# Sorting pass of a graph network: one-hots of the next chunk made group by group instead of a chunk at once

## What was changed

The one-hots of the next chunk are made in seven pieces, one behind the ranking of each group, instead of all in group 3. They are stored by group: within a group the four tiles' values lie side by side, where they lay 26 tiles wide. A small table of numbers in that layout is made once. TensorE and the pick on VectorE read the new layout, and TensorE waits for the one-hots group by group instead of once a chunk.

```diff
@@ -486,6 +486,21 @@
     c.mark(k.nc.vector.tensor_tensor(k.hi_hot[b][:], k.iota_b[:, 0:HI, :], bc(k.hi_b[:, cols], 1, HI), ALU.is_equal))
 
 
+def group_hot(k, b, g, rows):
+
+    m = min(G, T - g * G)
+    of = (k.lo_hot if rows == P else k.hi_hot)[b]
+    return of[:].rearrange("p l t -> p (l t)")[:, g * G * rows:(g * G + m) * rows].rearrange("p (l t) -> p l t", t=m)
+
+
+def group_onehots(k, c, n, b, g):
+
+    m = min(G, T - g * G)
+    cols = bass.ds(n * T + g * G, m)
+    c.mark(k.nc.vector.tensor_tensor(group_hot(k, b, g, P), k.iota_g[:, :, 0:m], bc(k.lo_b[:, cols], 1, P), ALU.is_equal))
+    c.mark(k.nc.vector.tensor_tensor(group_hot(k, b, g, HI), k.iota_g[:, 0:HI, 0:m], bc(k.hi_b[:, cols], 1, HI), ALU.is_equal))
+
+
 def sort(k):
 
 
@@ -494,6 +509,7 @@
     nc = k.nc
     with ExitStack() as ctx:
         tile, bank, sem = helpers(k, ctx)
+        k.iota_g = tile("iota_g", [P, P, G], BF16)
         lo_away = [tile(f"lo_away{b}", [P, G * P], BF16) for b in range(2)]
         lo_hot_t = [tile(f"lo_hot_t{b}", [P, G * P], BF16) for b in range(2)]
         dst_hot = [tile(f"dst_hot{b}", [P, G * P], BF16) for b in range(2)]
@@ -549,7 +565,7 @@
         with nc.Block() as block:
             @block.sync
             def _(sp):
-                sp.wait_ge(s_set, 1)
+                sp.wait_ge(s_set, 2)
 
                 def body(i):
                     for b in range(2):
@@ -620,7 +636,6 @@
                     for b in range(2):
                         n = 2 * i + b
                         pe.wait_ge(s_fields[b], 16 * (i + 1))
-                        pe.wait_ge(s_hot, 2 * n + 2)
                         for g in range(GROUPS):
                             q = n * GROUPS + g
                             m = size(g)
@@ -632,9 +647,9 @@
                             wait(pe, s_dst_hot, q)
                             nc.tensor.matmul(p_dst[:, 0:m * P], k.select[:, TO, :], rows, start=True, stop=True).then_inc(s_dst, 1)
                             pe.wait_ge(s_table, q + 1)
+                            pe.wait_ge(s_hot, 2 * q + 2)
                             for j in range(m):
-                                t = g * G + j
-                                last = nc.tensor.matmul(p_place[:, 0:HI], k.lo_hot[b][:, :, t], k.hi_hot[b][:, :, t],
+                                last = nc.tensor.matmul(p_place[:, 0:HI], group_hot(k, b, g, P)[:, :, j], group_hot(k, b, g, HI)[:, :, j],
                                                         start=False, stop=True, skip_group_check=True)
                             last.then_inc(s_placed, 1)
 
@@ -659,7 +674,7 @@
 
             @block.scalar
             def _(act):
-                act.wait_ge(s_set, 4)
+                act.wait_ge(s_set, 5)
 
                 def lo_one_hot(q, b, g):
 
@@ -745,20 +760,23 @@
             def _(dve):
                 v = nc.vector
                 c = Chain(dve, s_dve, 2 * 2 * GROUPS)
-                hot = Chain(dve, s_hot, 4)
+                hot = Chain(dve, s_hot, 4 * GROUPS)
+                v.tensor_copy(k.iota_g[:], k.iota_b[:, :, 0:G]).then_inc(s_set, 1)
                 v.memset(zero_q[:], 0.0).then_inc(s_set, 1)
                 for b in range(2):
                     v.memset(rec[b][:, :, GATE + 1:H0], 0.0).then_inc(s_set, 1)
+                dve.wait_ge(s_set, 1)
                 hot.begin(0)
-                onehots(k, hot, bass.ds(0, T), 0)
+                for g in range(GROUPS):
+                    group_onehots(k, hot, 0, 0, g)
                 v.tensor_copy(k.table[1][:, 1, :], k.table[0][:, 1, :]).then_inc(s_set, 1)
-                dve.wait_ge(s_set, 4)
+                dve.wait_ge(s_set, 5)
                 for b in range(2):
                     v.tensor_tensor(table_rest[b][:, 1, :], k.table[b][:, 1, :], upper(k.table[b])[:, 1, :], ALU.subtract).then_inc(s_set, 1)
-                dve.wait_ge(s_set, 6)
+                dve.wait_ge(s_set, 7)
                 for b in range(2):
                     v.tensor_tensor(table_low[b][:, 1, :], table_rest[b][:, 1, :], upper(table_rest[b])[:, 1, :], ALU.subtract).then_inc(s_set, 1)
-                dve.wait_ge(s_set, 8)
+                dve.wait_ge(s_set, 9)
 
                 def pick(q, b, g, gb):
 
@@ -766,7 +784,7 @@
                     dve.wait_ge(s_look, q + 1)
                     v.tensor_tensor(
                         picked[:, 0:n, :, :], p_look[gb][:, 0:n * 2 * HI].rearrange("p (g a h) -> p g a h", a=2, h=HI),
-                        bc(k.hi_hot[b][:, :, g * G:g * G + n].rearrange("p h t -> p t h"), 2, 2), ALU.mult).then_inc(s_picked, 1)
+                        bc(group_hot(k, b, g, HI).rearrange("p h t -> p t h"), 2, 2), ALU.mult).then_inc(s_picked, 1)
 
                 def summed(q, n, i, b, g):
                     dve.wait_ge(s_picked, q + 1)
@@ -826,10 +844,8 @@
                             last.then_inc(s_ranked, 1)
                             if older:
                                 summed(older[0] * GROUPS + older[3], *older)
-                            if g == 3 and not at_end(i, b):
-                                wait(dve, s_look, n * GROUPS)
-                                onehots(k, hot, bass.ds(n * T + T, T), 1 - b)
-                                hot.wait()
+                            if not at_end(i, b):
+                                group_onehots(k, hot, n + 1, 1 - b, g)
                             if older:
                                 c.wait()
                                 placed(*older)
```

## The program it belongs to

```python
edge_index = jnp.stack([src, dst])
h = jnp.maximum(_layernorm(x, axis=-1), 0.0)
x = x + _L0_gnn_ref(edge_index, edge_type_2, h, ...)       # sigmoid gate of the head, segment_sum of gate * tail
h = jnp.maximum(_layernorm(x, axis=-1), 0.0)
x = x + _L1_gnn_ref(h, edge_index, edge_attr_32, ...)      # segment softmax over row, segment_sum of alpha * msg
return x

# in both layers the sums go by the source node:
aggr_emb = jax.ops.segment_sum(neighbor_emb, edge_index[0], num_segments=N_ENTITIES)
```

## Baseline

| | |
|---|---|
| time, median of 3 runs (lowest to highest) | 7056.29 us (7017.6 to 7067.39) |
| the profiled execution's own time, its span | 7014.26 us, 7012.5 us |
| granted TensorE clock, mean | 0.521 |
| busy: TensorE matmul | 2920.4 us (42%) |
| busy: VectorE | 3985.6 us (57%) |
| busy: ScalarE | 2791.6 us (40%) |
| busy: GpSimd | 3343.5 us (48%) |
| GpSimd, the scatters of the sorting pass (L587) | 1612 instructions, 1624.3 us |
| sorting pass, first to last one-hots of a chunk | 14.9 to 3540.1 us |

### Its profile

The page is one execution under the profiler, slowest core; times in us unless marked ns, Lnnn a source line. Parts: engine busy times, 40 slices in busy tenths (PEclk is TensorE's granted clock), DMA queues, the critical chain, the costliest instruction groups (busy, mean ns, idle before and its releaser), DMA issues. The chain is left out here.

```text
span 7012.5 us, 76735 instructions
## 1 busy us (share of the span) xinstructions
PE 2920.4 (42%) x21444; PEld 1841.5 (26%) x21445; DVE 3985.6 (57%) x8183; ACT 2791.6 (40%) x5478; POOL 3343.5 (48%) x3386
## 2 busy tenths in 40 slices
PE   7644444444444444444435775222222222222224
PEld 6422222222222222222215773011111111111113
DVE  9755555555555555555536772556555556555553
ACT  3333333333333333333321223455555555555542
POOL 0344444444444444444443004666666666666651
PEclk8555555555555555555556765555555555555555
DMA  4111111111111111111116643333333333333320
GB/s 67 49 49 48 57 50 50 50 48 48 55 51 50 49 49 48 48 57 50 50 36 132 125 87 80 97 94 103 103 103 105 102 101 106 101 96 111 96 69 16
DMA packets 669066, 505.11 MB, mean 72 GB/s; under 512 B 566237, under 2 KB 583005, under 8 KB 668868
## 3 DMA queue, kind: packets, MB, share of 16 engines
q1 hardware_dynamic: 550868, 246.86, 14.5%
q0 software_dynamic: 108640, 196.86, 9.6%
q10 hardware_dynamic: 9360, 59.56, 2.2%
HBM read 289.86 MB, written 213.16 MB: 72 GB/s over the span
## 5 line engine op out<-in xcount | busy, mean ns | idle before, releaser
L587 POOL DMA_INDIRECT records<-rec,place x1612 | 1624.3, 1008 | 2042.9 <-ACTq L725 1310.3
L1298 POOL DMA_INDIRECT got_a<-kv_table,idx_a x1612 | 1558.0, 966 | 882.2 <-issue 490.0
L822 DVE SCALAR_TENSOR_TENSOR same_before<-p_src,src_f,before 128x128 bf16<-128x128 f32 x1612 | 774.9, 535 | 0.0
L807 DVE TENSOR_TENSOR table_rest<-table 128x49 f32<-128x49 f32 x434 | 94.6, 218 | 1142.6 <-ACT table L671 905.3
L671 ACT COPY table<-p_place 128x49 f32<-128x49 f32 x434 | 90.7, 209 | 1514.5 <-issue 1376.0
L637 PE MATMUL p_place<-hi_hot,lo_hot 128*128 128x49 bf16 x1612 | 232.6, 275 | 1061.4 <-ACT table L671 910.4
L674 ACT ACTIVATE lo_away<-p_lo,minus_number 128x512 bf16<-128x512 f32 x434 | 285.4, 658 | 671.8 <-remote 359.5
L615 PE MATMUL p_h<-window,dst_hot 128*128 128x64 bf16 x4836 | 332.5, 240 | 483.2 <-ACT h_gated L693 387.3
L1314 PE MATMUL p_a<-ident,flat_attr 128*128 128x128 f32 x434 | 123.5, 433 | 948.5 <-issue 786.3
L637 PEld LDWEIGHTS p_place<-hi_hot,lo_hot 128*128 128x128 bf16 x1612 | 144.6, 155 | 1402.0 <-ACT table L671 957.3
L1433 DVE TENSOR_TENSOR relu<-relu,soft 128x896 f32<-128x896 f32 x62 | 68.1, 1098 | 760.4 <-issue 399.1
(11 more groups left out here) (358 smaller groups left out, 8948.8 us busy)
## 6 DMA issues: line engine op xcount, KB each, us to landing
sums<-packed_a ACTq DMA_DIRECT2D x62, 936.0 KB
q_starts<-zero_q SPq DMA_DIRECT2D x62, 884.0 KB
rec_r<-records SPq DMA_DIRECT2D x124, 442.0 KB
qin<-q_starts SPq DMA_DIRECT2D x62, 884.0 KB
attr_a<-records SPq DMA_DIRECT2D x62, 442.0 KB
records<-rec,place POOLq DMA_INDIRECT x1612
got_a<-kv_table,idx_a POOLq DMA_INDIRECT x1612
stage<-in_edge_attr SPq DMA_DIRECT2D x61, 416.0 KB
```

What stands on the lines that cost most here:

```text
L587: nc.gpsimd.indirect_dma_start(k.records, bass.IndirectOffsetOnAxis(ap=place[b][:, t:t + 1], axis=0), rec[b][:, t, :], None).then_inc(s_se ...
L822: last = v.scalar_tensor_tensor(same_before[:, first:first + j + 1, :].rearrange("p g e -> p (g e)"), p_src[:, 0:(j + 1) * P], k.src_f[:, ...
L1298: nc.gpsimd.indirect_dma_start(got[b][:, t, :], None, k.kv_table, bass.IndirectOffsetOnAxis(ap=idx[b][:, t:t + 1], axis=0)).then_inc(s_got ...
```

## On the chip

Change in run time: +1.6%.

The changed kernel takes 7164.44 us (median of 10 runs, 7111.22 to 7195.52) where the kernel before takes 7049.49 us in the same comparison (7017.6 to 7067.39): 1.0162 times as long, 95% interval 1.0127 to 1.0196, about 115 us. The profiled execution is longer by 144 us (span 7156.6 us).

A forecast was written before the change was run, and what follows sets the result against it. Prediction: scatter issue (some 34 us), then groups 6, 0 and 1 (about 20 us) set a chunk's 56 us. Terms 1.4 - 0.6 - 0.4 = 0.4 us over 61 chunks add about 25 us to 7056; forecast 7075 us, range 6980 to 7190.

The forecast's parts named there:

- Per-group one-hots cost 0.68 us: Sorting pass, VectorE: one-hots of a 708-element group cost 0.68 us, the short group 0.5, a chunk 4.6 instead of 2.7.
- 1.4 us of them stay in the stretch from the last scatter to the next records: Groups 6, 0 and 1: one-hots add 1.9 us, VectorE's wait in group 0 absorbs about 0.5, 1.4 per chunk stays.
- faster picks give 0.4 us back: VectorE's picks in the sorting pass: perhaps 0.2 us saved on each 822 ns pick, 0.4 us in the chunk's sum.
- The held scatter is a loss of 1.26 us: GpSimd's scatter stretch: a scatter takes 2.22 us beside the long one-hots, neighbours 0.96; half of 1.26 returns, 0.6 per chunk.
- ScalarE's next copy starts only when the last scatter is out: Sorting pass, first stretch: 26 scatters, some 34 us, hold back ScalarE's next table copy, which follows 20.05 us of idle time.
- The sum, 25 us: Sorting pass: 1.4 - 0.6 - 0.4 = 0.4 us slower per chunk over 61 chunks, about 25 us.
- One way to slower: Longer program makes VectorE stop early in the scatter stretch; slower by 2.5 us a chunk, 7210 us; slower overall 0.33.
- The other way, one-hots at half rate: One-hots on runs of four elements cost twice in groups 0 and 1; 2.5 us a chunk, 7210 us; slower overall 0.33.

## Looking back

### Why the prediction was right in direction and too small

The main cause of the measured 1.0162: the change took away a pause in GpSimd's scatters, and without it TensorE finishes one group of each chunk less while scatters are issued. In the kernel before, VectorE's long one-hots (1.88 + 0.82 us) held the fifth scatter of 59 of the 62 chunks for 2.22 us instead of 0.96. In that pause the signals of TensorE's matmuls, which come up to 31 us behind the matmuls' modelled ends while scatters are issued, came through, and the table copy of group 5 was made 9.0 us after the first scatter. The short one-hots (415 and 253 ns) hold no scatter that long (the mean is 960 ns); group 5 is then copied at 36.8 us, and the chunk period grows from 55.6 to 58.8 us. The sorting pass went from 3462.5 to 3650.1 us. Putting nothing but a fill of 1.28 us on GpSimd between the fourth and fifth scatter of the changed kernel brought the pass to 3451 us and the time to 6998.95 us, 0.9907 of the kernel before. And where the kernel before made its one-hots in twelve short pieces, still all in group 3, a scatter was held in only 38 of 55 chunks: in these group 5 was copied at 10.8 us and the next records came at 55.6, in the 17 others at 36.9 and 59.5.

Point by point:

- *Per-group one-hots cost 0.68 us, and 1.4 us of them stay in the stretch from the last scatter to the next records; faster picks give 0.4 us back.* The sizes were right: 668 ns, and picks of 558 instead of 822 ns. Their sum was too high: from the copy of group 0 to the next chunk's first scatter it is 16.1 us before and 16.0 after, so the one-hots cost nothing there on balance; that waits and shorter picks absorb them is argued, not shown. The Trainium skill, SBUF — State Buffer, Door 1: The DMA port swizzle, says that consecutive accesses to the same 16-byte line run at full rate and that each access that crosses to a new line pays a penalty. The trace agrees: the pick reads its bf16 one-hots 8 bytes apart now, 52 before, and takes two thirds of the time.
- *The held scatter is a loss of 1.26 us, half of which comes back as 0.6 us.* This step failed, in sign and size. The scatters did get shorter, 33.85 to 32.58 us from first to last, but nothing came of it: a fill of 1.28 us behind the twentieth scatter, which lengthened them to 33.9 us, left the pass at 3656 us. The hold was worth 3.2 us a chunk to the kernel, since it let one group through.
- *ScalarE's next copy starts only when the last scatter is out.* Only roughly, and this is where the account went wrong first. TensorE's last lagging signal came 37.0 to 37.7 us after the first scatter on average in eight kernels, whose scatters took 32.6 to 33.9 us; with the late fill, 33.9 us of scatters, it was 37.1, in the kernel before, with as long scatters, 37.6. The prediction read ScalarE's 20.05 us of idle time without asking which signal ended it; it was a look of TensorE, 23.54 us behind its modelled end.
- *The sum, 25 us, and 7075 us for the time (7056 and 25 make 7081).* The sorting pass alone lost 188 us in the profiled executions. The attention layer was 42 us shorter there, for a reason that is open, and the medians differ by 115 us. That the time lay within the stated range is luck. One way to slower in the prediction came near the outcome: that VectorE stops early in the scatter stretch, at 2.5 us a chunk, because the program is longer. VectorE did stop a group earlier, at 3.2 us a chunk, but it waited for the table of group 5 and so for TensorE's late signal; the early pause, with the same program on VectorE, undid it. The other way, one-hots at half rate, did not come: 668 ns a group.

What stays open: by what means the scatters delay TensorE's signals (the issuing or the transfers behind it, and whether the matmuls themselves end late, as their ends are modelled), and why an early pause of 1.28 us frees them while one of 0.57 us, or one 20 us later, does not help. Also open is why the attention layer, with the same code, took from 2356 to 2672 us in the kernels of this study; TensorE's signals lag in it too, but no run shows whether that is the reason.

### What to carry to other kernels

A stall on an engine beside the path can be what paces it well: before removing a hold, see in the trace what else moves during it. Where the profile shows no one that an engine waited for ("issue" here), compare the time of the semaphore that ends the wait with the end of the instruction that raises it. And where a scatter loop on GpSimd runs beside TensorE, a short pause early in it is a cheap thing to try; its place and length decide (a sorting pass of 3451 us against 3656 for the same fill 16 scatters later).

### What the runs showed of the hardware

- While GpSimd issues indirect scatters, one per 1.27 us, TensorE's semaphores rise up to some 31 us behind the modelled end of their matmuls; between the scatters of two chunks the lag is 0.01 us. Beside the indirect gathers of the attention layer they lag too, one matmul by 8.73 us. The Trainium skill, SBUF — State Buffer, Who interferes with whom, says "PE and ACT never wait on anyone"; that is said of SBUF ports, and whether the ports play a part in the lag no run shows.
- The same section says that a VectorE instruction with two SBUF inputs contends with a GpSimd instruction that reads SBUF, and that the one who comes later is blocked. The trace agrees on the hold: 2.22 us for a scatter beside the long one-hots, 0.96 on average beside the short ones. A held scatter ends 0.83 us after the long instruction does, in each of the three kernels that have one, so the length of the hold is a matter of phase: 1.26 us where the scatter is issued with 1.39 us of the instruction to run, 0.5 us where 0.66 us are left.
